# Row statistics mostly on VectorE, an earlier scatter, a third buffer in the dense stage, and the expert rows summed onto the output in memory

**Profiler page.** How to read it: one execution, slowest core, us unless ns; L and a number is a source line. 1 busy time by engine, 2 the same in 40 slices (tenths; PEclk the granted TensorE clock), 3 DMA queues, 4 the chain that set the end, 5 groups by cost and what they waited for, 6 DMA issues and landing times.

```text
span 1536.8 us, 20551 instructions
## 1 busy us (share of the span) xinstructions
PE 1469.6 (96%) x6682; PEld 1172.5 (76%) x6682; DVE 1248.4 (81%) x1627; ACT 1095.3 (71%) x1162; POOL 885.7 (58%) x630
## 2 busy tenths in 40 slices
PE   8999999999999999999998798999999999999997
PEld 6777787877877877778776587888888887877664
DVE  4778788888887887888888687889898988888775
ACT  4567677677677676776774677788887878788664
POOL 0105735637557457456364148777887887587662
PEclk9999999999999999999999899999999999999999
DMA  8879999999999999999997987889898899888399
GB/s 327 303 302 348 366 360 361 377 345 344 378 347 354 364 345 364 363 344 384 338 350 262 371 315 271 332 327 337 327 335 326 327 338 331 287 274 283 110 219 229
DMA packets 141720, 498.06 MB, mean 324 GB/s; under 512 B 33024, under 2 KB 39120, under 8 KB 141614
## 3 DMA queue, kind: packets, MB, share of 16 engines
q1 hardware_dynamic: 119694, 466.12, 82.3%
q0 software_dynamic: 21920, 30.64, 7.6%
HBM read 460.22 MB, written 36.31 MB: 323 GB/s over the span
## 4 chain that ended last, share of the span: by engine, by line
PE 49%; DVE 15%; POOL 14%; issue 8%; ACT 7%; DMA 5%; SPq 2%; POOLq 0%; ACTq 0%; DVEq 0%
PE p_agg L501 13%; PE p_agg L496 11%; PE p_agg L497 11%; DVE s_a_lo L952 9%; ACT s_a_hi L742 4%; POOL s_rs L1316 3%; DMA s_raw<-rr 3%; POOL s_rs L1304 2%; POOL zs L1346 2%; POOL s_rs L1312 1%; POOL s_rs L1305 1%; PE p_hid L478 1%; PE p_hid L589 1%; PE p_hid L591 1%; PE p_hid L590 1%
## 5 line engine op out<-in xcount | busy, mean ns | idle before, releaser
L952 DVE TENSOR_TENSOR s_a_lo<-s_raw,s_a_hi 128x1500 fp32r<-128x1500 f32 x520 | 885.8, 1718 | 139.4 <-PE p_agg L501 84.4
L742 ACT ACTIVATE s_a_hi<-s_raw 128x1500 fp32r<-128x1500 f32 x520 | 750.1, 1454 | 207.9 <-PE p_agg L501 184.9
L496 PE MATMUL p_agg<-s_a_hi,s_h_hi 128*128 128x500 f32 x1560 | 630.6, 404 | 10.2 <-ACT s_a_hi L742 10.1
L497 PE MATMUL p_agg<-s_a_hi,s_h_lo 128*128 128x500 f32 x1560 | 611.7, 392 | 0.0
L501 PE MATMUL p_agg<-s_a_lo,s_h_hi 128*128 128x500 f32 x1560 | 449.3, 396 | 33.9 <-DVE s_a_lo L952 31.0
L1346 POOL DMA_INDIRECT zs<-s_rows,s_idx x136 | 231.9, 1705 | 306.3 <-DVE s_idx L1080 211.8
L501 PEld LDWEIGHTS p_agg<-s_a_lo,s_h_hi 128*128 128x128 f32 x1560 | 290.2, 190 | 120.2 <-DVE s_a_lo L952 63.3
L496 PEld LDWEIGHTS p_agg<-s_a_hi,s_h_hi 128*128 128x128 f32 x1560 | 297.4, 191 | 75.3 <-ACT s_a_hi L742 17.9
L497 PEld LDWEIGHTS p_agg<-s_a_hi,s_h_lo 128*128 128x128 f32 x1560 | 297.3, 191 | 57.9 <-issue 3.2
L1355 POOL DMA_INDIRECT rr<-s_ysb,s_dests x192 | 277.4, 1445 | 102.7 <-issue 53.1
L1324 POOL TENSOR_TENSOR s_gt<-s_ebase,s_gt 125x32 f32<-125x32 f32 x20 | 130.8, 6538 | 37.2 <-DVE s_gt L1006 37.1
(11 more groups left out here) (214 smaller groups left out, 1478.6 us busy)
## 6 DMA issues: line engine op xcount, KB each, us to landing
s_raw<-adj SPq DMA_DIRECT2D x520, 750.0 KB, 6.6
s_wraw<-w SPq DMA_DIRECT2D x56, 256.0 KB
s_zt<-zs SPq DMA_DIRECT2D x48, 264.0 KB, 3.1
s_raw<-rr POOLq DMA_DIRECT2D x34, 256.0 KB, 6.7
s_xtok<-x_tok SPq DMA_DIRECT2D x20, 256.0 KB, 5.6
s_xt<-x_t SPq DMA_DIRECT2D x20, 250.0 KB, 6.7
zs<-s_early SPq DMA_DIRECT2D x18, 264.0 KB, 5.7
out_s<-s_x1s SPq DMA_DIRECT2D x17, 256.0 KB, 6.5
```

Of the source, the lines that this page charges most:

```text
L496: mm(o, h_hi[:, k * D:(k + 1) * D], hi, start=(k == 0), stop=False)
L497: mm(o, h_lo[:, k * D:(k + 1) * D], hi, start=False, stop=False)
L742: fn(a_hi[:, n % HIS, :], raw[:, n % RAW, :], ACT.Copy).then_inc(hi_made, 1)
L952: tt(a_lo[:, n % LOS, :], raw[:, n % RAW, :], a_hi[:, n % HIS, :].bitcast(F32), ALU.subtract)\
```

**Timings so far.**

| | before |
|---|---|
| median of 3 runs | 1539.0 us |
| profiled execution, span in the profile | 1538.6 us, 1536.8 us |
| TensorE, VectorE, ScalarE, GpSimd busy | 96%, 81%, 71%, 58% |
| mean granted clock of TensorE | 0.987 of full |
| chain that ended last | PE 49%, DVE 15%, POOL 14%, issue 8%, ACT 7%, DMA 5% |
| rounding and low part of a chunk | 1454 ns (L742), 1718 ns (L952), 520 times |
| GpSimd's x^-0.5 (L1316) | 2655 ns mean, 21 times |
| accumulating DMAs (L1336) | 34 of 256 KB, 6.7 us median to landing |
| loads and stores of out_s around them | 17 and 17 of 256 KB |

**Computes.**

```
x = x + relu(adj @ (item_feat @ W_item.T + b_item) + layernorm(x) @ W_user.T + b_user)   # adj 10000 x 10000, fp32
z = layernorm(x)
probs = softmax(z @ gate_w + gate_b)              # 8 experts, the best two kept
for e in 8 experts:
    y_e = gelu(z @ W1[e] + b1[e]) @ W2[e] + b2[e] # 128 -> 256 -> 128
x = x + sum over e of cw[:, e] * y_e              # cw: probability of the two kept, else 0
```

**Change tried.** Four parts change together.

Row statistics: all the steps on bn_stats' output were GpSimd's (11 instructions in a chain). Now VectorE does all of them but the power. The chunk numbers at which these steps, the second normalisation, the gate and the slots stand are moved by 2 to 4 chunks.

Scatter: the indirect DMAs send 128 rows each in place of 125 (the three more go to spare rows behind zs) and stand 4 chunks earlier. The filling of a group's ends stands 2 chunks earlier, and weights, tiles and bias buffers have other offsets.

Dense stage: g has three buffers in place of two.

Sums: there is no load, no store and no SBUF buffer any more. Fourteen accumulating DMAs, seven for each half of rr, go from rr in memory onto out_s in memory. All are issued by GpSimd behind its last send, and the second seven wait for the first seven.

```diff
+PAIRS = 6
-X1_AT, X1T_AT, BN2_AT, BN1_AT, X1S_AT, LG_AT, LN2_AT = 1, 1, 4, 5, 4, 11, 12
-TAILHI_AT, TAILLO_AT, SOFT_AT, TOP1_AT, TOP2_AT, LN1_AT = 9, 10, 16, 17, 18, 15
-PREFIX_AT, LN1T_AT, SLOT_AT, LN1C_AT = 19, 17, 21, 20
+X1_AT, X1T_AT, X1S_AT, BN1_AT, BN2_AT, FIN_AT, LG_AT, LN2_AT = 1, 1, 4, 3, 4, 7, 8, 9
+TAILHI_AT, TAILLO_AT, SOFT_AT, TOP1_AT, TOP2_AT, LN1_AT = 6, 7, 12, 13, 14, 11
+PREFIX_AT, LN1T_AT, SLOT_AT, LN1C_AT = 15, 13, 17, 16
-FILL_AT = [(hi + 1) * CH + 6 for lo, hi in GROUPS]
+FILL_AT = [(hi + 1) * CH + 4 for lo, hi in GROUPS]
...
         def dg(d):
-            return g[:, 0:2 * UB] if d % 2 else flat[:, 0:2 * UB]
+            return (flat[:, 0:2 * UB], g[:, 0:2 * UB], flat[:, 2 * UB:4 * UB])[d % 3]
...
-                if d >= 2:
-                    act.wait_ge(gl_made, o - 1)
+                if d >= 3:
+                    act.wait_ge(gl_made, o - 2)
...
+            def variances(j):                      # VectorE
+                lo, hi = SUBS if j == 0 else 0, SUBS if j == BLOCKS else 2 * SUBS
...
+                row = [rs[0:TS, i, lo:hi] for i in range(RS)]
+                even, odd = bn[0:TS, lo:hi, 1], bn[0:TS, lo:hi, 4]
+                tt(row[3], even, odd, ALU.subtract)
+                tt(row[4], bn[0:TS, lo:hi, 2], bn[0:TS, lo:hi, 5], ALU.add)
+                tt(row[0], even, odd, ALU.add).then_inc(rs_step, 1)
+                dve.wait_ge(rs_step, 2 * j + 1)
+                nc.vector.tensor_scalar(row[4], row[4], 1.0 / D, EPS, ALU.mult, ALU.add)
+                nc.vector.scalar_tensor_tensor(out=row[3], in0=row[3], scalar=0.25, in1=row[3],
+                                               op0=ALU.mult, op1=ALU.mult).then_inc(rs_step, 1)
+                dve.wait_ge(rs_step, 2 * j + 2)
+                tt(row[5], row[3], row[4], ALU.add).then_inc(var_made, 1)
+            def shifts(j):                         # VectorE
+                lo, hi = SUBS if j == 0 else 0, SUBS if j == BLOCKS else 2 * SUBS
+                dve.wait_ge(pow_made, j + 1)
...
+                nc.vector.scalar_tensor_tensor(out=rs[0:TS, 2, lo:hi], in0=rs[0:TS, 1, lo:hi], scalar=-0.5,
+                                               in1=rs[0:TS, 0, lo:hi], op0=ALU.mult, op1=ALU.mult)\
+                    .then_inc(rs_made, 1)
-            def rstd(j):                           # GpSimd, the whole chain
+            def power_of_rs(j):                    # GpSimd
+                pool.wait_ge(var_made, j + 1)
...
+                gp.tensor_tensor(rs[0:TS, 1, lo:hi], rs[0:TS, 5, lo:hi], mhalf[0:TS, lo:hi], ALU.pow)\
+                    .then_inc(pow_made, 1)
...
-                            out_offset=bass.IndirectOffsetOnAxis(ap=idx[0:TS, j:j + 1].bitcast(U32), axis=0),
-                            in_=rows[k][0:TS, s, :], in_offset=None).then_inc(scattered, 16)
+                            out_offset=bass.IndirectOffsetOnAxis(ap=idx[:, j:j + 1].bitcast(U32), axis=0),
+                            in_=rows[k][:, s, :], in_offset=None).then_inc(scattered, 16)
...
-            def comb_add(p, k):
...
-                gp.dma_start(comb(p), rr[row:row + T, :].rearrange("(p s) d -> p (s d)", s=SUBS), accum_op=ALU.add)\
-                    .then_inc(comb_added[p % CB], 16)
+            def add_rank(i, k):
+
+                blocks = GROUPS[0][1] // PAIRS
+                first, last = (i * blocks, (i + 1) * blocks) if i < PAIRS else GROUPS[1]
+                if k == 0:
+                    pool.wait_ge(rr_zeroed, 16 * 3)
+                    pool.wait_ge(x1_stored, 16 * last)
+                    for j in range(2):
+                        pool.wait_ge(sent[j], 16 * SUBS * tiles_of(j, NTG[0] if i < PAIRS else NT))
+                else:
+                    pool.wait_ge(rank0_added, 16 * (PAIRS + 1))
+                rows_of = slice(first * T, last * T), slice(k * RANK + first * T, k * RANK + last * T)
+                out, new = (t[rows, :].rearrange("(p s) d -> p (s d)", p=P) for t, rows in zip((out_s, rr), rows_of))
+                gp.dma_start(out, new, max_dma_last_dim=8192, accum_op=ALU.add).then_inc((rank0_added, rank1_added)[k], 16)
...
-                    if c == BN1_AT:
-                        rstd(b)
+                    if c == BN2_AT:
+                        power_of_rs(b)
...
+            power_of_rs(BLOCKS)
+            power(BLOCKS - 1)
+            for k in range(2):
+                for i in range(PAIRS + 1):
+                    add_rank(i, k)
```

More of the change, by code:

```diff
@@ L46 @@
 ZROWS = SPARE0[1] + T
+ZDUMP = P - TS
 W = 132
 RANK = S * T
+PAIRS = 6
 DUMP = 2 * RANK
@@ L52 @@
 CWR = 32
-X1_AT, X1T_AT, BN2_AT, BN1_AT, X1S_AT, LG_AT, LN2_AT = 1, 1, 4, 5, 4, 11, 12
-TAILHI_AT, TAILLO_AT, SOFT_AT, TOP1_AT, TOP2_AT, LN1_AT = 9, 10, 16, 17, 18, 15
-PREFIX_AT, LN1T_AT, SLOT_AT, LN1C_AT = 19, 17, 21, 20
-TABLE_AT = (21, 22, 23)
+X1_AT, X1T_AT, X1S_AT, BN1_AT, BN2_AT, FIN_AT, LG_AT, LN2_AT = 1, 1, 4, 3, 4, 7, 8, 9
+TAILHI_AT, TAILLO_AT, SOFT_AT, TOP1_AT, TOP2_AT, LN1_AT = 6, 7, 12, 13, 14, 11
+PREFIX_AT, LN1T_AT, SLOT_AT, LN1C_AT = 15, 13, 17, 16
+TABLE_AT = (17, 18, 19)
 XT_LOAD, X1S_STORE, TAIL_LOAD, XTOK_LOAD = 8, 10, 20, 25
@@ L61 @@
 RS = 6
+BIAS = 6
 XR = 8
-CB = 12
-FILL_AT = [(hi + 1) * CH + 6 for lo, hi in GROUPS]
-FIRST_W1 = [at + E // 2 + 4 for at in FILL_AT]
+FILL_AT = [(hi + 1) * CH + 4 for lo, hi in GROUPS]
+FIRST_W1 = [at + E // 2 + 1 for at in FILL_AT]
 STEP = [(FIRST_W1[1] - FIRST_W1[0]) / NTG[0], (NCH - 2 - FIRST_W1[1]) / NTG[1]]
@@ L75 @@
 SPLIT_AT = [w - (1 if o < NT else 2) for o, w in enumerate(W1_AT)]
[L76 to L79, removed]
+W_LOAD = [0, 0] + [w + 5 for w in W1_AT[:NT - 2]] + [NCH - 3, NCH - 2]
+ZT_LOAD = [0, 0] + [max(W1_AT[k - 2] + 5, FILL_AT[k >= NTG[0]] + E // 2) for k in range(2, NT)]
 LAST = NCH + ND + 5
@@ L102, in build @@
 def build(nc, adj, adj_tail, x_tok, x_t, feat_t, feat_tail, wi_t, bb, bsel_d, wu_t, gate_w, gate_b,
-          w12, b12, b2, ident_d, tri_d, w8_d, base_d, dest_d, sel_d, ints_d, out_s, out_d, zs, rr):
+          w12, b12, b2, ident_d, tri_d, w8_d, base_d, dest_d, sel_d, ints_d, idx_d, out_s, out_d, zs, rr):
     ctx = ExitStack()
@@ L132, in build @@
         wt = sb("wt", [P, 3, 2, 2 * HID], F32R)
-        bias = sb("bias", [P, 4, 3])
+        bias = sb("bias", [P, BIAS, 3])
         dbias = sb("dbias", [P, E, 3])
@@ L168, in build @@
         rs2, rs1 = rs[:, :, 0:SUBS], rs[:, :, SUBS:2 * SUBS]
-        consts = sb("consts", [P, 4, 2 * SUBS])
+        mhalf = sb("mhalf", [P, 2 * SUBS])
         ebase = sb("ebase", [P, SUBS * E])
@@ L175, in build @@
         tsl = sb("tsl", [P, 2, SUBS, E])
+        idx0 = sb("idx0", [P, 2 * SUBS])
         idx = sb("idx", [P, 2 * SUBS], I32)
@@ L213, in build @@
         bn1_made, bn2_made, rs_step, rs_made = sem("bn1_made"), sem("bn2_made"), sem("rs_step"), sem("rs_made")
+        var_made, pow_made = sem("var_made"), sem("pow_made")
         ln1_normed, ln1_turned, ln1_copied, ln2_normed = (
@@ L228, in build @@
         sent = [sem("sent0"), sem("sent1")]
[L229 to L232, removed]
+        rr_zeroed, rank0_added, rank1_added = sem("rr_zeroed"), sem("rank0_added"), sem("rank1_added")
         wbc_ready, gw_made, out_made, stored = sem("wbc_ready"), sem("gw_made"), sem("out_made"), sem("stored")
-        NL = 12
+        NL = 13
         fbuf = [g[:, :], wraw[:, :, :].rearrange("p a n -> p (a n)")]
@@ L281, in yrows @@
             return ysb[:, k % 2, :]
-        def comb(p):
-            c0 = 2 * UB + p % CB * T
-            return flat[:, c0:c0 + T]
         def parts_made(o):
@@ L331, in load_w @@
                     sp.wait_ge(h_prod, CH + 1)
-                if 4 <= o < NT:
-                    sp.wait_ge(gelu_done, o - 3)
-                    sp.wait_ge(yt_made, o - 3)
+                if BIAS <= o < NT:
+                    sp.wait_ge(gelu_done, o - BIAS + 1)
+                    sp.wait_ge(yt_made, o - BIAS + 1)
                 e = sp.value_load(tab[0:1, 1, o:o + 1], min_val=0, max_val=E - 1) if o < NT else o - NT
@@ L338, in load_w @@
                 if o < NT:
-                    sp.dma_start(bias[:, o % 4, :], b12[bass.ds(e, 1)].rearrange("a p n -> (a p) n"))\
+                    sp.dma_start(bias[:, o % BIAS, :], b12[bass.ds(e, 1)].rearrange("a p n -> (a p) n"))\
                         .then_inc(w_loaded[o % 2], 16)
@@ L354, in load_zt @@
                     .then_inc(zt_loaded[k % 2], 16)
[L356 to L368, removed]
             def out_store(q):
@@ L395, in _ @@
                     for dst, src in ((wu, wu_t), (ident, ident_d), (gatew, gate_w), (gateb, gate_b),
-                                     (w8, w8_d), (base0, base_d), (dest0, dest_d), (ints, ints_d)):
+                                     (w8, w8_d), (base0, base_d), (dest0, dest_d), (ints, ints_d),
+                                     (idx0, idx_d)):
                         sp.dma_start(dst[:, :], src).then_inc(late_loaded, 16)
@@ L445, in _ @@
             load_w(NT + 3)
[L446 to L452, removed]
```

(78 more changed lines are left out.)

**Estimate beforehand.** TensorE was taken to bound the stream of chunks, with only its waits to be won: 1539 - 14 (statistics) - 4 (scatter and fill) - 2 (third buffer) + 3 (sums) = 1522 us, range 1503 to 1546.

**Effect.** The kernel now needs 2.3% less time.

The kernel took 1502.6 us (median of 4 runs, 1498.5 to 1505.0) against 1538.7 us beside it: ratio 0.977, 95% interval 0.974 to 0.979, so 36 us less. In a second group of runs it took 1503.1 us against 1537.0 (0.978, 0.977 to 0.980), 34 us less.

What follows compares the result with a forecast made beforehand.

Steps and rivals of the forecast that it cites:

- three gains: Waits for the row statistics in the chunk stream, 14 us; earlier scatter and fill, 4 us; third dense buffer, perhaps 2 us.
- one risk: Sums at the kernel's end: adding in memory may cost more than in SBUF, 3 us in the likeliest case.
- I count 14 of the 23.4 us as gained.: First 13 blocks: of TensorE's 23.4 us waiting for low parts, usually through ScalarE standing for GpSimd's statistics, 14 us go.
- the halving: First 13 blocks: only 14 of 23.4 us counted as gained, against VectorE's seven added operations and DMA engines 0.96 busy.
- Scatter 4 chunks earlier, fill 2 chunks earlier: two chunks less of standing, 4 us gained.: After block 12: SyncE's queue stood 11.1 us for the scatter, TensorE lost 10.1 us; two chunks of 2.3 us less.
- The third dense buffer gives perhaps 2 us more.: Dense stage: a third buffer for g gains perhaps 2 us.
- Sums, 3 us lost in the likeliest case: Sums behind the last send: adding in memory may cost more than in SBUF, so 3 us are added to the time.
- a sum onto memory at twice the price as the strongest way to the slower side: Sums at the end: twice a sum onto SBUF, 110 us behind a last send near 1443 us; kernel ends near 1553.
- 50 us had been inferred for the 34 sums: Old sums at the end: 68 transfers took 75 us; less 25 us for the 34 plain ones, 50 us remain.
- sums and matmuls end nearly together before: End of the kernel before: sums start behind the last send, 1461.3 us; dense matmuls end at 1527.9 us, both nearly together.

**Why the prediction was wrong.**

The direction was right, and so was the source, GpSimd's chain of statistics. The path from it to TensorE was told by half, three gains were sized far too small, one loss was not seen at all, and one risk did not come about.

The main cause of the 36 us: in each block ScalarE, in front of the second normalisation, and VectorE, in front of the logits, stood for the row statistics, because GpSimd's chain of eleven small instructions took 13.5 us and its users were placed too close behind it. ScalarE lost 34.1 us in 12 blocks and VectorE 26.3 us, the parts of the chunks behind them were late, and TensorE starved. The number that shows it is not the change's own: the kernel before with only the users of the statistics moved 1 to 2 chunks later, and the slow chain left on GpSimd, took 1505.7 us against 1537.0, 31.3 us less; with only the chain shortened by giving VectorE all but the power, and the users left in place, it took 1504.6 us. Either cure ends the wait, and with it blocks of 60.4 us become blocks of 57.4 and 57.7 us.

- **"I count 14 of the 23.4 us as gained."** This is the step that failed most. The gain was 31.4 us by the end of block 12, over 13 blocks. The path was told by half: the prediction laid TensorE's waits to ScalarE standing and chunks going unrounded, but 19.4 of the 23.4 us are waits for a low part of VectorE's that started right behind VectorE's own wait for the statistics (2.2 us, 12 times). As both engines stood for the same chain, the cure was the same. In size, first, the halving had no ground: it was made for VectorE's load and the DMA engines' busy share of 0.96, and neither cost much: blocks of 57.7 us with the steps on VectorE stand against 57.4 us with them on GpSimd and their users later. VectorE went from 50.7 to 51.5 us busy a block, the DMA share to 0.98 and 0.99 at 370 GB/s, and ScalarE waited 1.1 us in all for a load in 60 to 737 us. Secondly, the recorded waits were too short a measure. Matmuls of 500 columns started 0.225 us apart, but each is drawn 0.39 us long, so a wait is counted from the modelled end: in one block of the kernel before, a matmul started at 429.35 us, the next could have at 429.58 and did at 431.34, 1.76 us later, where the wait is given as 1.60. Recorded waits of 1.8 us a block fell to 0.3, while the blocks became 2.1 to 3.0 us shorter. Thirdly, four of the blocks before ran at a granted clock of 0.97 (one of them took 60.9 us against 60.1) and none after did; those are the blocks that gained 2.6 to 3.0 us. Whether the clock dipped because of the stalls isn't shown. The Trainium skill, "Perfetto Trace Analysis", Identifying the Most-Contended Engine, says that matmul busy time is a poor measure of how close a kernel is to its limit, as matmuls are pipelined; the trace agrees, with TensorE 96% busy before and 36 us won.
- **Scatter 4 chunks earlier, fill 2 chunks earlier: two chunks less of standing, 4 us gained.** SyncE's queue stood 7.0 us in place of 11.1, as forecast. But tiles follow the filling sooner, and TensorE waited 5.0 us for the first tile's rows, so its waits in that stretch fell from 13.6 to 10.0 us. With the chunk numbers of the tile work as before and the new scatter they were 7.3 us, and there the gain shows to be larger than forecast: from the end of block 12 to that of block 14 this kernel took 159.0 us, and the kernel before with only the chain shortened, which has the same tile numbers and the old scatter, took 172.4 us, at granted clocks of 0.98 and 0.94. That is 13.4 us by two traces; no run moves the scatter alone, and the steps ahead of it stand earlier too.
- **"The third dense buffer gives perhaps 2 us more."** It gave 7: with two buffers the changed kernel took 1510.4 us against 1503.1. The mechanism was plain in the trace before, 28.4 us of ScalarE waiting in 21 of 24 steps for the low part before a gelu. TensorE's own recorded waits there were only 3.6 us, but it started 76 matmuls in 20 us where 20 / 0.225 would be 89, so it was not at its pace. In 25 us of the changed kernel's dense stage it started 104 with three buffers and 92 with two.
- **Sums, 3 us lost in the likeliest case, and a sum onto memory at twice the price as the strongest way to the slower side.** The estimate of the work was good: 50 us had been inferred for the 34 sums, and each half took some 25.5 us in memory. So a sum onto memory cost no more than one onto SBUF, and no cost was to be put on it. Nor did sums and matmuls end nearly together before: the last matmul started 9.3 us before the end, with sums still to be stored behind it, and the prediction had no gain for that. Afterwards the sums ended before the dense stage, and the last matmul stood 3.7 us before the end, 5.6 of the 11.7 us won behind block 19; the other 6.2 us are the dense stage's. But the route through memory isn't shown to be what won them: putting the old sums back into the changed kernel gave 1506.2 us, a loss too small to be sure of, with the last matmul 4.4 us before the end. The old sums started 14.0 us after the end of block 19 there, and 26.7 us after it in the kernel before, where GpSimd's statistics of the last block, with a wait of 9.0 us for VectorE, stood in front of the last two tiles' sends; the change puts them behind.
- **What was not seen: the chunk numbers of the tile work.** The diff moves the tiles' starts and the loads of their rows, and the sum had no term for it. With the old numbers alone put back the changed kernel took 1492.2 us against 1503.1. The trace shows 11.6 us of TensorE waiting for tile rows and for their low parts in the last two blocks of the stream, against 0.8 us.

By the medians the parts add up so: the shorter chain alone won 32.4 us. All of the change but the tile numbers won 44.8 us (1492.2 against 1537.0), so the scatter, the third buffer and the sums brought 12.4 us more, 7.3 of them the buffer's. The tile numbers took 10.9 us back, which leaves the 33.9 us measured beside it. How the other 5 us divide isn't told apart by runs. Between the traces of the kernel with only the shorter chain (1501.8 us) and the changed kernel with the old tile numbers (1489.8 us), 13.4 us are won in blocks 13 and 14 and 4.2 us behind block 19, where a wait of 4.5 us for a gelu is new, and 4.1 us are lost in blocks 1 to 12.

**What to carry to other kernels.**

On engines that run in order, an instruction placed before its input is ready can hold up every later one. Look for the wait in front of the first user on each engine, and compare the producer's length with the distance in the schedule; moving the user by a chunk or two can be worth as much as a faster producer. Size such a gain from the pace that the bottleneck keeps when undisturbed (here 0.225 us from one matmul to the next) and not from its recorded waits or busy share. When a change also moves other steps of the schedule, put each set of numbers back by itself: here a fine change carried a loss of 11 us with it.

**What the runs showed of the hardware.**

- GpSimd's addition of 125x8 numbers took 0.20 us beside an idle VectorE and up to 3.23 us beside VectorE's subtraction of two SBUF tensors, which took 1718 ns on average with GpSimd's chain beside it and without. The Trainium skill, "SBUF — State Buffer", Who interferes with whom, says that a VectorE instruction with two SBUF inputs contends with a GpSimd one that reads SBUF, and that the one issued first decides which of them is held; the trace agrees in that GpSimd's instructions stretch to the length of the subtraction (1.7 us), and the 3.2 us ones to nearly two of them.
- Accumulating DMAs from memory onto memory added 4.46 MB (17 x 256 KB) in 25.5 us, 175 GB/s of rows added, half the 355 GB/s of the plain loads of the stream, and about as fast as was estimated for sums onto SBUF (8.9 MB in 50 us, with the plain loads and stores around them taken off at 355 GB/s).
- The last two blocks of one and the same kernel took 199.2 us in one profile and 204.2 us in another, 2.8 us of it by how long tiles' rows took to arrive (3.8 and 6.6 us of waits); the granted clock of the stretch was 1.00 and 0.98.
